# A feed-forward / attention / feed-forward block on eight cores: layer-norm statistics moved into the stage before, the attention's normalisation and last head shared with ScalarE, the weights split in two parts

### What does this kernel compute?

```python
def block(x):                                   # (4, 1024, 128), float32
    x = x + 0.5 * ffn(layernorm(x))
    x = x + attention(layernorm(x) * gamma)     # 16 heads of 64, causal, ALiBi, 2 null keys a head,
    x = x + 0.5 * ffn(layernorm(x))             # l2-normalised queries and keys
    return x

def ffn(x):                                     # 32 experts x 4 sets, groups of 32 tokens
    grouped = x.reshape(b, s // 32, 32, d)
    logits = einsum('bntd,des->bntes', grouped, Wc) + bc + tie
    perm = (logits == max(logits, axis=-3))     # each expert takes one token of each group
    taken = einsum('bntd,bntes->bnesd', grouped, perm)
    inner = relu(einsum('bnesd,esdf->bnesf', taken, W1) + b1)
    result = einsum('bnesf,esdf->bnesd', inner, W2) + b2
    return einsum('bnesd,bntes->bntd', result, perm)
```

### What was edited?

The statistics of the next layer norm are made in the stage that makes x, right behind each addition to x, into a buffer of the whole program (`bn_a`, `bn_2`); only the aggregation is left behind the seam. In attention ScalarE subtracts the mean and multiplies by the inverse deviation for tiles 4 to 7. The products of the last pair of heads go to four banks instead of two, and ScalarE scales the second head, so that VectorE adds two tiles at once. The weights are split in two parts, the first in the middle of the first stage. The last result of the first stage is kept in two halves. The clearing of `hb2` moves behind the split, and the second feed-forward stage has fewer filler products.

```diff
@@ ffn
-            keep_clock(nc, ident, ps[7][:, 0:P], 20 if opening else 6)
-            for m, products in enumerate((4, 4, 3)):
+            keep_clock(nc, ident, ps[7][:, 0:P], 20 if opening else 4)
+            for m, products in enumerate((4, 4, 3) if opening else (3, 3, 2)):
...
             def turned(i):
+                if TWICE == 1 and i == tiles // 2:
+                    pe.wait_ge(r_kept, STEPS + 1)
...
+            if j == STEPS - 1 and TWICE == 1:
+                for q in range(2):
...
+                    nc.vector.tensor_tensor(by_tile(R[:, :, mine]), by_tile(got), b2[...], ALU.add).then_inc(r_kept, 1)
+                return
...
-                for s in range(BY_ACT):
+                for s in range(by_act(j)):            # by_act: NS in step 2 of the first stage, else NS - 1
...
+                if opening and j == 1:
+                    opening["scalar_between"](act)
...
+            def statistics(m):
+
+                if bn_next is not None:
+                    dve.wait_ge(x_added, m + 1)
+                    for t in range(2 * m, 2 * m + 2):
+                        nc.vector.bn_stats(bn_next[:, t, :], x[:, t, :])
+
             for i in range(1, tiles, 2):
+                if tiles > TURNED and i == tiles - 1:
+                    add_output(0)
                 keep_turned("dve", dve, i)
             for m in range(tiles // 2):
...
+                if m or tiles <= TURNED:
+                    add_output(m)
+                if m:
+                    statistics(m - 1)
+            statistics(tiles // 2 - 1)
@@ attention, ScalarE
             ins.then_inc(null_keys_ready, 1)
+            act.wait_ge(nm_ready, 1)
+            for t in range(NK // 2, NK):
+                ins = nc.scalar.activation(zn[:, t, :], x[:, t, :], ACT.Identity, bias=nm[:, t - NK // 2:t - NK // 2 + 1])
+            ins.then_inc(zn_centred, 1)
...
+            for m in range(HP // 2):
+                place_values(m)
...
+            for t in range(NK // 2, NK):
+                ins = nc.scalar.activation(zn[:, t, :], zn[:, t, :], ACT.Copy, scale=rstd[:, t:t + 1])
+            ins.then_inc(zn_ready[1], 1)
...
+            for m in range(HP // 2, HP):
+                ins = place_values(m)
+            ins.then_inc(nvb_ready, 1)
@@ attention, the last pair of heads: VectorE (last_output)
+                for u in range(2):
+                    two = slice(2 * u, 2 * u + 2)
...
+                    for t in range(2 * u, 2 * u + 2):
+                        ins = nc.vector.scalar_tensor_tensor(x[:, t, :], (bank, more)[u][:, P * t:P * t + P], rtotal[pair % KEEP][:, t, 0:1], x[:, t, :], ALU.mult, ALU.add)
+                    ins.then_inc(h_added, 1)
+                    if u:
+                        statistics(dve, 0)
+                    dve.wait_ge(h_added, u + 1)
+                    dve.wait_ge(h_scaled, u + 1)
+                    nc.vector.tensor_tensor(x[:, two, :], x[:, two, :], scaled[:, two, :], ALU.add).then_inc(x_added, 1)
+                statistics(dve, 1)
@@ build
-            nc.gpsimd.memset(hb2[:, :, :, :], 0.0)
...
-            pool.wait_ge(qkv_high, 1)
-            nc.gpsimd.tensor_tensor(wl[:, :, :, :], w_all[:, :, :, :], wh[:, :, :, :].bitcast(F32), ALU.subtract)
+            for n, pairs in enumerate((slice(0, 4), slice(4, HP + 1))):
+                pool.wait_ge(qkv_high, n + 1)
+                nc.gpsimd.tensor_tensor(wl[:, pairs, :, :], w_all[:, pairs, :, :], wh[:, pairs, :, :].bitcast(F32), ALU.subtract)
+            nc.gpsimd.memset(hb2[:, :, :, :], 0.0)
...
+        def first_high(act):
             act.wait_ge(qkv_loaded, 16)
-            nc.scalar.copy(wh[:, :, :, :], w_all[:, :, :, :]).then_inc(qkv_high, 1)
+            copy_high(0)
```

More of the change, by code:

```diff
@@ L68, in newton_rsqrt, with aggregate @@
         pool.wait_ge(step, 1).then_inc(step, -1)
[L71 to L76, removed]
+def aggregate(nc, dve, step, tiles, bn, mv):
     for t in range(tiles):
@@ L86, in keep_clock, with ffn @@
         nc.tensor.matmul(out, ident[:, :], ident[:, :], start=True, stop=True)
-def ffn(nc, x, tiles, ident, tie, weights, loaded, pre, hb, zeroed=None, opening=None):
+def ffn(nc, x, tiles, ident, tie, weights, loaded, pre, hb, zeroed=None, opening=None, bn=None, bn_next=None):
     wc, bcol, w1, b1, w2, b2 = weights
@@ L119, in ffn @@
     Y_BANKS = (7, 3, 0, 1)
-    BY_ACT = NS - 1
+    by_act = lambda j: NS if opening and j == 2 else NS - 1
     with ExitStack() as ctx:
@@ L128, in ffn @@
         perm = sb("perm", [P, tiles, P])
-        bn = sb("bn", [P, tiles, 6])
+        measured = bn is not None
+        if not measured:
+            bn = sb("bn", [P, tiles, 6])
         mv = sb("mv", [P, tiles, 2])
@@ L168, in ffn @@
         y_full = sem("y_full")
+        x_added = sem("x_added")
         part = lambda q: slice(SIZE * q, SIZE * q + SIZE)
@@ L245, in second @@
             def second(j):
-                for by in ("act", "dve"):
-                    pe.wait_ge(h_by[by], (OUTER * j) // INNER + 1)
+                block = (OUTER * j) // INNER
+                pe.wait_ge(h_by["act"], block + 1)
+                if by_act(block) < NS:
+                    pe.wait_ge(h_by["dve"], sum(by_act(b) < NS for b in range(block + 1)))
                 if j >= len(R_BANKS):
@@ L316, in keep_results @@
             mine = slice(OUTER * NS * j, OUTER * NS * (j + 1))
+            if j == STEPS - 1 and TWICE == 1:
+                for q in range(2):
+                    by_tile = lambda a: a.rearrange("p (g i) c -> p g i c", g=PER)[:, :, tiles // 2 * q:tiles // 2 * (q + 1), :]
+                    got = r_bank(j)[:, :].rearrange("p (c n) -> p n c", n=NG)
+                    nc.vector.tensor_tensor(by_tile(R[:, :, mine]), by_tile(got), b2[:, mine].unsqueeze(1).unsqueeze(1).to_broadcast([P, PER, tiles // 2, OUTER * NS]), ALU.add).then_inc(r_kept, 1)
+                return
             got = r_bank(j)[:, :].rearrange("p (e c) -> p e c", e=OUTER)[:, :, 0:NS * NG].rearrange("p e (s n) -> p n e s", s=NS)
@@ L371, in _ @@
                 opening["vector"](dve)
[L373 to L378, removed]
+            if not measured:
+                for t in range(tiles):
+                    if opening and t % (tiles // 2) == 0:
+                        opening["tokens"](dve, 2 * t // tiles)
+                    ins = nc.vector.bn_stats(bn[:, t, :], x[:, t, :])
+                ins.then_inc(step, 1)
+                dve.wait_ge(step, 1).then_inc(step, -1)
             for t in range(tiles):
@@ L418, in _ @@
                 dve.wait_ge(raw_ready, j + 1)
-                for s in range(BY_ACT, NS):
+                for s in range(by_act(j), NS):
                     rows = slice(F * s, F * s + F)
                     ins = nc.vector.tensor_scalar(hb[rows, mine, s, :], raw[rows, mine, :], 0.0, None, ALU.max)
-                ins.then_inc(h_by["dve"], 1)
+                if by_act(j) < NS:
+                    ins.then_inc(h_by["dve"], 1)
                 while done < STEPS and (OUTER * done) // INNER < j:
@@ L427, in _, with add_output @@
                 keep_results(dve, j)
+            def add_output(m):
+                dve.wait_ge(y_full, m + 1)
+                pair = slice(2 * m, 2 * m + 2)
+                nc.vector.scalar_tensor_tensor(x[:, pair, :], ps[Y_BANKS[m]][:, 0:2 * P].rearrange("p (t d) -> p t d", t=2), 0.5, x[:, pair, :], ALU.mult, ALU.add).then_inc(x_added, 1)
+            def statistics(m):
[3 more added lines that the diff above has]
+                        nc.vector.bn_stats(bn_next[:, t, :], x[:, t, :])
             for i in range(1, tiles, 2):
+                if tiles > TURNED and i == tiles - 1:
+                    add_output(0)
                 keep_turned("dve", dve, i)
             for m in range(tiles // 2):
-                dve.wait_ge(y_full, m + 1)
-                pair = slice(2 * m, 2 * m + 2)
-                nc.vector.scalar_tensor_tensor(x[:, pair, :], ps[Y_BANKS[m]][:, 0:2 * P].rearrange("p (t d) -> p t d", t=2), 0.5, x[:, pair, :], ALU.mult, ALU.add)
+                if m or tiles <= TURNED:
[3 more added lines that the diff above has]
+            statistics(tiles // 2 - 1)
 PE_STEPS = """
@@ L468, in read_steps, with attention @@
     return steps, banks
-def attention(nc, x, ident, small, wh, wl, dist, shared):
+def attention(nc, x, ident, small, wh, wl, dist, shared, bn, bn_next):
     gcol, nk, wo, wqT = small
@@ L529, in attention @@
         nullT = sb("nullT", [P, P])
-        bn = sb("bn", [P, NK, 6])
         mv = sb("mv", [P, NK, 2])
+        nm = sb("nm", [P, NK // 2])
         var = sb("var", [P, NK])
@@ L536, in attention @@
         tmp2 = sb("tmp2", [P, NK])
+        scaled = sb("scaled", [P, SLOTS, P])
         zn = prob[SLOTS - 1][:, 0, :].rearrange("p (t d) -> p t d", t=NK)
@@ L542, in attention @@
         outT = ctx.enter_context(nc.psum_tensor("a_outT", [P, 4 * P], F32))
-        zn_ready = sem("zn_ready")
+        zn_ready = [sem(f"zn_ready{q}") for q in range(2)]
```

(107 more changed lines are left out.)

### What did one profiled run look like?

The page is one execution under the profiler, slowest core; times in us unless marked ns, Lnnn a source line. Parts: engine busy times, 40 slices in busy tenths (PEclk is TensorE's granted clock), DMA queues, the critical chain, the costliest instruction groups (busy, mean ns, idle before and its releaser), DMA issues. The chain is left out here.

```text
span 266.2 us, 7414 instructions; the slowest of 8 cores (259.8 to 266.2 us)
## 1 busy us (share of the span) xinstructions
PE 236.1 (89%) x2799; PEld 210.1 (79%) x2799; DVE 188.3 (71%) x528; ACT 155.3 (58%) x409; POOL 98.2 (37%) x260
## 2 busy tenths in 40 slices
PE   6874987889767999999999999999999998677894
PEld 6754975889646988988988989889889878465883
DVE  2566456647669598799799789799799775456353
ACT  2325382424617958948948959769679675023221
POOL 8801309100637437537447447356463000000000
PEclk9999799569856999999999999999999999999799
DMA  6999520000000000000000000000000000000001
GB/s 139 265 283 325 183 66 0 4 0 0 0 0 4 0 2 4 1 2 1 0 5 0 0 4 4 1 2 0 2 2 1 2 0 2 2 1 1 5 2 39
DMA packets 3203, 9.04 MB, mean 34 GB/s; under 512 B 480, under 2 KB 2400, under 8 KB 2784
## 3 DMA queue, kind: packets, MB, share of 16 engines
q1 hardware_dynamic: 3168, 8.58, 10.9%
HBM read 8.31 MB, written 0.26 MB: 32 GB/s over the span
## 5 line engine op out<-in xcount | busy, mean ns | idle before, releaser
L888 ACT ACTIVATE a_prob<-a_prob,a_neg_max 128x1024 f32<-128x1024 f32 (+3 forms) x64 | 52.7, 826 | 28.1 <-DVE a_neg_max L988 28.1
L988 DVE CUSTOM_DVE_ANT_0 a_prob<-a_ring,dist,a_null_min 128x512 f32<-128x512 f32 (+1 forms) x64 | 44.6, 735 | 6.7 <-PE a_ring L763 6.7
L771 PE MATMUL a_ring<-ident,a_prob 128*128 128x128 f32 x320 | 41.1, 276 | 1.6 <-DVE a_probT L974 1.6
L771 PEld LDWEIGHTS a_ring<-ident,a_prob 128*128 128x128 f32 x320 | 35.7, 141 | 5.5 <-issue 3.2
L789 PEld LDWEIGHTS a_outT<-a_probT,a_v 128*64 128x64 f32 x640 | 34.8, 137 | 2.8 <-issue 2.6
L789 PE MATMUL a_outT<-a_probT,a_v 128*64 128x128 f32 x640 | 36.9, 274 | 0.0
L881 ACT COPY a_probT<-a_ring 128x512 f32<-128x512 f32 (+1 forms) x56 | 26.3, 563 | 8.0 <-PE a_ring L771 8.0
L654 POOL TENSOR_TENSOR a_unit<-a_vectors,a_rnorm 128x512 f32<-128x512 f32 x22 | 22.4, 1044 | 21.1 <-DVEq L1046 19.9
L678 POOL TENSOR_TENSOR a_square<-a_vectors 128x512 f32<-128x512 f32 x21 | 21.9, 1041 | 18.1 <-ACT a_vectors L909 16.1
L817 PE MATMUL a_ring<-wh,a_xh 128*128 128x256 f32 (+2 forms) x72 | 25.2, 350 | 1.0 <-DVE a_xl L1074 1.0
L974 DVE COPY a_probT<-a_ring 128x512 f32<-128x512 f32 (+1 forms) x40 | 21.7, 575 | 5.9 <-PE a_ring L771 5.9
(11 more groups left out here) (170 smaller groups left out, 455.7 us busy)
## 6 DMA issues: line engine op xcount, KB each, us to landing
w<-in_W SPq DMA_DIRECT2D x2, 2048.0 KB, 14.0
w_all<-in_w_qkv SPq DMA_DIRECT2D x1, 1728.0 KB, 21.5
x<-in_x SPq DMA_DIRECT2D x2, 256.0 KB, 4.4
wo<-in_w_out SPq DMA_DIRECT2D x1, 512.0 KB, 3.7
wqT<-in_w_qT SPq DMA_DIRECT2D x1, 512.0 KB, 4.6
dist<-in_dist SPq DMA_DIRECT2D x1, 512.0 KB, 6.1
out_x<-x SPq DMA_DIRECT2D x1, 256.0 KB, 2.3
small<-in_small SPq DMA_DIRECT2D x1, 69.5 KB, 4.0
```

Source lines behind the costliest of these rows:

```text
L771: ins = nc.tensor.transpose(bank[:, P * (j % 4):P * (j % 4) + P], prob[t][:, h, P * j:P * j + P], ident[:, :])
L888: nc.scalar.activation(p, p, ACT.Exp, bias=neg_max[a][:, t, h:h + 1], scale=-1.0, accum_out=row_sum[a][:, t, h:h + 1]).then_inc(exp_done[t ...
L988: nc.vector.tensor_tensor_reduce(out=prob[t][:, h, first:end], in0=bank[:, 0:end - first], in1=dist[:, N - wide(t) + first:N - wide(t) + e ...
```

### How long did it take before?

| | before |
|---|---|
| median of 3 runs | 268.27 us (267.73 to 268.59) |
| the profiled execution | 268.05 us, span 266.2 us on core 7 |
| spans of the eight cores | 259.8 to 266.2 us |
| busy, core 7 | PE 89%, DVE 71%, ACT 58%, POOL 37% |
| mean granted TensorE clock | 0.941 (core 7) to 0.974 |
| clock, 47.2 to 59.4 us | 0.58 of full |
| clock, 228 to 248 us | 1.00; 248 to 266.2 us: 0.89 |

### What happened to the run time?

Faster: a run takes 0.75% less time than it did.

| | before | after |
|---|---|---|
| slowest core, median | 268.06 us (8 runs) | 266.37 us (8 runs) |
| ratio | | 0.9925 [0.9902, 0.9949] |
| the profiled execution | 268.05 us, span 266.2 (core 7) | 265.9 us, span 264.1 (core 0) |
| spans of the eight cores in it | 259.8 to 266.2 us | 257.4 to 264.1 us |

The change is faster by 1.7 us by the medians and by 2.0 us by the ratio.

A forecast was written before the change was run, and what follows sets the result against it. The prediction took the change to act only at the two seams where stages meet: 0.2 us at the first plus 0.6 us at the second, 0.8 us off 268.27, gives 267.5 us, range 265.4 to 269.1.

The forecast's parts named there:

- The clock: Whole kernel: rival named with the experiments, that the gain comes from TensorE's clock; no size or chance given.
- the prediction's first sentence: Whole kernel: the change acts only where one stage ends and the next begins; between 82 and 228 us nothing moves.
- First seam: First feed-forward stage to attention: stage closes 0.2 us earlier, as the split subtraction leaves the path; gain 0.2 us.
- the earlier normalisation: Start of attention: normalisation finishes up to 2.5 us sooner, but little is gained, as transposes wait behind 20 filler passes.
- Second seam: Attention to the last stage: statistics end at 233.5 us, aggregation starts near 233.85 against 234.4; gain 0.6 us.
- Nothing between 82 and 228 us: Between the two places where stages meet: no time moves there; size zero.
- The way to the other side: Last stage: TensorE idles 0.4 us longer, enters at lower clock, ends 1.5 to 2 us later, 269.2 us; slower 0.20.

### Why was the prediction right in side and range, and too small by half?

The prediction was 267.5 us, 0.8 us faster than before; measured were 266.37 us and 1.7 us (ratio 0.9925 [0.9902, 0.9949]).

**The main cause.** Most of the gain comes from two places, of which the prediction had one. First, a clearing on GpSimd (`hb2`, 1.80 us) no longer holds up VectorE in the first layer norm: moved alone in the kernel before, it gave ratio 0.9968 [0.9935, 1.0001], 0.9 us on the slowest core, and 1.2 us on the mean of the eight cores (the mean core); put back alone in the changed kernel, it cost the mean core 0.7 us and the slowest 0.2 us, both within the spread. In the four traces with the clearing at the start, VectorE's way from the aggregation to the inverse deviations took 0.4 to 1.0 us longer on average than the 3.6 us of the four without it. Second, the seam between attention and the last stage is shorter: alone it gave ratio 0.9971 [0.9943, 0.9999], 0.8 us, and from the last products with w_out to the last stage's first transpose the cores took 8.4 to 8.7 us on average in the five profiled kernels that have it and 9.3 us in the three that do not. The seam between the first stage and attention adds less, and its share stays open.

**The clock** is the rival that no kernel here removes. The granted clock, averaged over cores and runs, was 0.956 of full before and 0.960 after, and within the runs of one kernel a core whose mean clock is 0.01 higher is about 1.5 us shorter. By this estimate 0.6 us of the mean core's 2.4 us go with the clock; whether the change brought that about is not shown. Set to one clock in the same way, the change gives 1.8 us, the clearing alone 0.9 us and the last seam alone 0.7 us.

**The step that failed** is the prediction's first sentence, that the change acts where one stage ends and the next begins. It also acts at 6 to 8 us: the moved clearing is in the diff, and the sum had no term for it. Before, the operation that adds epsilon to the variance, 8 columns, took 0.66 us on core 7 and ended at 8.43, when GpSimd's row of clearings that began with `hb2` at 5.51 had ended; after, it takes 0.17 us. The hint was in the trace of the kernel before: one operation with four times the time of its like. The Trainium skill, "SBUF — State Buffer", section "SBUF: two separate sides", says that a VectorE operation in a two-port mode and a GpSimd operation need the same pair of ports, and that whichever starts first holds it for its whole instruction while the other fully blocks. The trace agrees that VectorE stood still, and goes further: on core 6 before an operation that began at 7.48 us waited through more than twenty GpSimd instructions of 0.09 us.

**First seam, 0.2 us in the sum.** The prediction read it from core 7: there GpSimd's subtraction of the weights closed the stage at 46.90 us, and the moved statistics would take its place and end near 46.7. On core 0 after they ended at 46.75, and attention opened at 47.05 against 47.23. That the figures meet is luck: core 0 ran at the lower clock for longer in the first stage (0.90 and 0.50 of full in 20 to 24 and 24 to 28 us, against 1.00 and 0.84 on core 7 before), and the moved clearing is in the figure too. One core was also not enough. On four of the eight cores before, VectorE and not GpSimd closed the stage, 0.91 us behind TensorE's last product; with the statistics in front of the seam it is 2.13 us on every core, 1.2 us more. Where GpSimd closed it, the split wins: without the split the changed kernel measured 267.51 us, with it 266.54 us, the clearing at its old place in both, and the trace without it shows a wait for GpSimd of up to 0.8 us on five cores, 0.4 us on the mean. The two nearly cancel. From TensorE's last product to the first projection of attention the cores took 12.6, 13.4 and 13.8 us on average in three traces without these changes and 13.0, 13.2 and 12.7 us in three with them. The runs leave the seam's share open: with all the changes of the first stage and this seam, the clearing among them, the mean core won 1.5 us, against 1.2 us for the clearing alone; with the clearing at its old place the change measured 262.1 us on the mean core, against 263.5 us with the last seam alone. That the earlier normalisation brings little because TensorE's filler stands in front of the transposes was right: after the change the tokens were ready at 52.1 us and TensorE came at 55.7; with 4 filler passes instead of 20 the changed kernel took 264.47 us, ratio 0.9863 [0.9813, 0.9914], 1.9 us less than the change.

**Second seam, 0.6 us.** Right in mechanism and size: the statistics were to end at 233.5 and ended at 233.27, aggregation was to start at 233.85 and started at 233.57, against 234.41 before. ScalarE's scaling, 1.14 us, ran beside VectorE. The mean over the cores is 0.77 us.

**Nothing between 82 and 228 us:** right; from the first projection to the last products with w_out the cores took 169.2 us before and 168.9 after.

**The way to the other side,** the lower clock after 0.4 us more of idle TensorE and less filler, came about in part and cost little. The idle time grew by 0.2 us, from 2.71 to 2.93. In the five profiled kernels with the last seam's changes the clock fell somewhere between 226 and 250 us on 34 of 40 cores, in the three without them on 13 of 24. On core 0 the granted clock fell to 0.86 and 0.72 of full in 232 to 236 and 236 to 240 us, which makes TensorE's 24 filler passes 4.71 us long, but the transposes behind them were 0.2 us late at most, and the experts' products ran at the higher level (2.4 GHz). On core 7 before, the fall came at 248 to 252 us (0.57), in the middle of those products, and there 16 of them took 3.58 us instead of 2.05 us. Apart from that the two cores have nearly the same clock from 44 to 228 us, and up to the last products with w_out they differ by 0.04 us. So of the 2.1 us between the two slowest spans 1.5 us are the place of one fall of the clock, and no run shows that the change moved it.

### What carries over to other kernels?

Read the trace for operations that take several times as long as others of their shape, at the start too: an idle GpSimd engine's clearings, which nobody waits for, can hold VectorE's critical chain, and moving one of them was worth about as much as the rebuilt seam before the last stage. Work won in front of an in-order queue is worth only what the queue's head lets through, so look at the filler before taking work forward. With eight cores that lose their clock at different times, the slowest core's trace shows one history; compare each seam on all cores.

### What did the runs show of the hardware?

VectorE's small operation from SBUF to SBUF did not slip in between GpSimd's small clearings: on a core of the changed kernel with the weights in one piece it began at 7.59 us, when over twenty clearings of 0.09 us were still to come, and ended at 8.44 with the last of them. Behind the long clearing of 1.80 us one did get through: on core 6 before it ended at 7.34, the clearing at 7.31. The bn_aggr instructions beside the same clearings took 0.64 us for eight as ever. Writes on GpSimd beside VectorE's copies from PSUM showed nothing of the kind: during the moved clearing (42.14 to 43.96 us) VectorE's copy of 128x512 took 0.69 us as ever.

The granted clock of TensorE fell to the lower of its levels, 1.2 GHz, somewhere in 22 to 34 us on 4 to 7 of the eight cores of each trace, and somewhere in 44 to 64 us on every core. TensorE had stood idle not long before: on core 0 after for 2.13 us in front of attention, and the clock fell at the end of it, at 47.1 us; on core 0 before for 0.91 us, until 46.98, and the clock fell at 48.4. Which core falls and when differs from execution to execution, and the spans of the cores with it, by 2 to 7 us within one profiled execution.
